# Attention in two passes over half the keys, with seven block products in place of eight

**Profile.** How to read it: one execution, slowest core, us unless ns; L and a number is a source line. 1 busy time by engine, 2 the same in 40 slices (tenths; PEclk the granted TensorE clock), 3 DMA queues, 4 the chain that set the end, 5 groups by cost and what they waited for, 6 DMA issues and landing times.

```text
span 1086.7 us, 16412 instructions; the slowest of 8 cores (1084.2 to 1086.7 us)
## 1 busy us (share of the span) xinstructions
PE 1061.8 (98%) x4988; PEld 483.5 (44%) x4988; DVE 651.8 (60%) x1398; ACT 316.6 (29%) x565; POOL 276.9 (25%) x244
## 2 busy tenths in 40 slices
PE   5999999999999999999999999999999999999996
PEld 4444444444444444444444444444444444444443
DVE  6176434335555555555555677666666665788876
ACT  4434343222222222222222213333333333122222
POOL 4000000101111111111111112665565556235250
PEclk9999999999999999999999999999999999999998
DMA  9968989923434444444443372253233324834333
GB/s 210 215 150 205 196 137 177 187 40 88 88 87 88 88 87 88 88 88 88 88 88 87 88 129 46 40 86 52 39 49 55 54 40 61 153 96 137 117 117 116
DMA packets 173349, 112.23 MB, mean 103 GB/s; under 512 B 146512, under 2 KB 150608, under 8 KB 173264
## 3 DMA queue, kind: packets, MB, share of 16 engines
q1 hardware_dynamic: 151680, 64.77, 28.3%
q0 software_dynamic: 20288, 41.95, 20.9%
q10 hardware_dynamic: 1296, 4.46, 1.4%
HBM read 83.89 MB, written 16.78 MB: 93 GB/s over the span
## 4 chain that ended last, share of the span: by engine, by line
PE 74%; DMA 8%; SPq 7%; DVE 6%; issue 3%; POOL 1%; DVEq 0%; ACT 0%; ACTq 0%; POOLq 0%
PE ps L815 20%; PE ps L728 19%; PE ps L709 18%; PE ps L890 6%; DMA xs<-x 5%; PE ps L886 5%; SPq L423 5%; PE ps L811 3%; DMA wjT_sb<-wjT 2%; SPq L389 2%; PE ps L821 2%; DMA wdT<-wdT 1%; DVE xn L1217 1%; DVE st L1200 1%; DVE st L1202 0%
## 5 line engine op out<-in xcount | busy, mean ns | idle before, releaser
L709 PE MATMUL ps<-s_FM,eT 128*128 128x512 bf16 x1024 | 223.8, 379 | 0.9 <-DVE S_sb L1263 0.9
L728 PE MATMUL ps<-s_tok,pT 128*128 128x512 bf16 x1024 | 223.5, 379 | 0.0
L709 PEld LDWEIGHTS ps<-s_FM,eT 128*128 128x128 bf16 x1024 | 100.2, 98 | 121.8 <-issue 1.3
L728 PEld LDWEIGHTS ps<-s_tok,pT 128*128 128x128 bf16 x1024 | 100.1, 98 | 120.9
L974 ACT ACTIVATE S_sb<-S_sb,nmx 128x1024 bf16<-128x1024 f32 x64 | 72.7, 1136 | 214.9 <-DVE nmx L1272 214.9
L1263 DVE TENSOR_SCALAR_CACHE_REDUCE S_sb<-ps 128x1024 f32<-128x1024 f32 x64 | 78.3, 1223 | 57.3 <-PE ps L709 49.3
L692 PE MATMUL ps<-xnT,wspT_sb 128*128 128x512 bf16 x448 | 97.2, 379 | 0.0
L1464 DVE TENSOR_TENSOR tmp<-tmp,ps 128x512 f32<-128x512 f32 x88 | 56.6, 684 | 57.9 <-POOL tmp L580 46.1
L815 PE MATMUL ps<-u_x,wraw 128*128 128x512 bf16 x352 | 90.0, 379 | 0.0
L815 PE MATMUL ps<-xn2T,wsum 128*128 128x512 bf16 x352 | 79.6, 379 | 0.0
L580 POOL TENSOR_TENSOR tmp<-tmp,tmp 128x512 f32<-128x512 f32 x44 | 62.5, 1450 | 50.7 <-ACT tmp L1014 50.7
(11 more groups left out here) (137 smaller groups left out, 1317.5 us busy)
## 6 DMA issues: line engine op xcount, KB each, us to landing
xs<-x SPq DMA_DIRECT2D x24, 512.0 KB, 6.0
xr<-x POOLq DMA_DIRECT2D x16, 512.0 KB, 5.5
x_sc<-xr POOLq DMA_DIRECT2D x16, 512.0 KB, 2.9
x1b<-x_sc SPq DMA_DIRECT2D x16, 512.0 KB, 3.9
out<-ob SPq DMA_DIRECT2D x15, 512.0 KB, 3.9
wraw<-wg POOLq DMA_DIRECT2D x24, 256.0 KB, 6.9
wraw<-wu POOLq DMA_DIRECT2D x24, 256.0 KB, 7.6
wdT<-wdT POOLq DMA_DIRECT2D x12, 512.0 KB, 10.9
```

The lines of the kernel that those rows point to most:

```text
L709: mm = pe.matmul(bank(2 * slot + half), e_t[:, j, cols], s_FM[:, j, m0:m0 + 512], start=(j == 0), stop=(j == KC - 1))
L728: mm = pe.matmul(bank(pv_bank(t) + nb), pT[:, m, :], s_tok[:, m, nb * 512:(nb + 1) * 512], start=(m == 0), stop=(m == NT - 1))
```

**Old kernel.**

| | before |
|---|---|
| median of 3 timed runs | 1089.06 us |
| lowest to highest | 1086.8 to 1121.75 us |
| the profiled execution | span 1086.7 us (the cores: 1084.2 to 1086.7 us) |
| granted TensorE clock, mean of the profiled core | 0.995 of full speed |
| PE busy | 1061.8 us (98%), 4988 matmuls |
| VectorE, ScalarE, GpSimd busy | 651.8, 316.6, 276.9 us |
| DMA | 112.23 MB, mean 103 GB/s |
| 0 to 20 us: PE busy | 8.28 us |
| 20 to 200 us: PE busy | 178.31 of 180 us |

**Reference program.**

```python
# layer norm without weights, then the attention block
s = einsum('bnd,od->bno', ln(x), W_spin) + b_spin          # 4096 x 1024 per batch entry
g = mean(s, axis=1) @ W_global.T                           # one row per batch entry
e = einsum('bnd,od->bno', s, W_J)
p = softmax(einsum('bnd,bmd->bnm', e, s) / sqrt(1024))     # 4096 x 4096
x = x + ln(tanh(beta * (s + g + p @ s)))
# then the gated network on 3072 hidden channels, int32 weights times 1/127
x = x + ln((silu(ln(x) @ wg.T) * (ln(x) @ wu.T)) @ wd.T)
```

**Modification.** Scores and values now go by pairs of query tiles (256 queries) and in two passes of 2048 keys. A chunk of scores (256 queries by 1024 keys) is a product of 2 x 2 blocks made from seven block products of 4 matmuls each (8 block products, 32 matmuls, before); the sums of blocks that they need are made by VectorE for the keys and by GpSimd for the queries. The values of the first pass (256 queries by 2048 keys by 1024 channels) are made in the same way from seven products of 8 matmuls; those of the second pass stay plain. The outputs of the products are put together by copies on ScalarE, sums on GpSimd and sums and maxima on VectorE, in one or two steps per bank of 512 columns. Only the first 2048 keys are formed before the first pass; the other 2048 are formed between the passes, from normalised inputs that went through DRAM. The queries go to DRAM and come back pair by pair, then with their block sums for the second pass. The first pass normalises its probabilities by its own row sums and stores its output to DRAM; the second rescales it and adds its own. The statistics of the two layer norms behind the tanh come from sums and squares on ScalarE. Buffers of the gated network lie elsewhere in SBUF; its products are unchanged.

```diff
...
-              [("e", 0), ("e", 1), ("s", 2), ("s", 3), ("s", 4), ("e", 2),
-               ("s", 5), ("s", 6), ("s", 7), ("e", 3)] for h in range(2)])
+              [("e", 0), ("e", 1), ("s", 2), ("s", 3), ("e", 2), ("e", 3)]
+              for h in range(2)])
...
+        def k_operand(c, m):
+            return {1: s_X[:, c, 0], 6: s_X[:, c, 1], 7: s_X[:, c, 2],
+                    2: k_quarter(c, 0, 0), 3: k_quarter(c, 0, 1),
+                    4: k_quarter(c, 1, 0), 5: k_quarter(c, 1, 1)}[m]
...
+            def e_load(n):
+                sl = n % 2
+                if n < 2:
+                    sp.wait_ge(d_es[0], 32)
+                    sp.wait_ge(p_q, q_done(2 * (n - 2) + 1, 6))
+                if n < NP:
+                    sp.wait_ge(d_es[(n // 2) % 2], 32 * (n // 4 + 1))
+                    if n >= 2:
+                        sp.wait_ge(d_ef[sl], 16 * (n // 2))
+                    sp.dma_start(out=e_r[sl][:], in_=e_sc[n]
+                                 ).then_inc(d_e[sl], 16)
+                else:
+                    sp.wait_ge(d_ef[sl], 16 * (NP // 2))
+                    sp.dma_start(out=e_all[sl][:], in_=ef_sc[n - NP]
+                                 ).then_inc(d_e[sl], 16)
+            def e_store(n):
+                sp.wait_ge(l_es, 5 * (n + 1))
+                sp.dma_start(out=ef_sc[n], in_=e_all[n % 2][:]
+                             ).then_inc(d_ef[n % 2], 16)
...
+            for k in range(NPT, NX):
+                xn_transpose(k)
+                if k + XAHEAD < NX:
+                    x_load(k + XAHEAD)
+                if k == NA - 1:
+                    stok_first(0)
+            stok_first(1)
+            ln_load(0)
+            e_load(0)
+            e_load(1)
...
+            def e_sum(n, m):
+                raw, ext = e_r[n % 2], e_x[n % 2]
+                a11, a12 = raw[:, 0:4, 0:P], raw[:, 4:8, 0:P]
+                a21, a22 = raw[:, 0:4, P:2 * P], raw[:, 4:8, P:2 * P]
+                gp.wait_ge(d_e[n % 2], 16 * (n // 2 + 1))
+                if m == 7:
+                    gp.wait_ge(l_es, e_sum_done(n, 5))
+                if m == 6:
+                    gp.wait_ge(l_es, e_sum_done(n, 2))
+                out, in0, in1, op = {
+                    1: (ext[:, 0], a11, a22, ALU.add),
+                    2: (ext[:, 1], a21, a22, ALU.add),
+                    5: (ext[:, 2], a11, a12, ALU.add),
+                    6: (a21, a21, a11, ALU.subtract),
+                    7: (a12, a12, a22, ALU.subtract)}[m]
+                gp.tensor_tensor(out=out, in0=in0, in1=in1, op=op
+                                 ).then_inc(l_es, 1)
+            def score_sum(k):
+                gp.wait_ge(a_qc, 3 * k + 2)
+                gp.tensor_tensor(out=cq[1][:], in0=cq[1][:], in1=cq[0][:],
+                                 op=ALU.add).then_inc(l_q, 1)
+            def score_rest(k, t):
+                gp.wait_ge(l_q, 3 * k + 1 + t)
+                gp.wait_ge(v_ev, 4 * k + 1 + t)
+                done = S_sb[:, t, k % 2, 512 * (1 - t):512 * (2 - t)]
+                gp.tensor_tensor(out=cq[t][:], in0=cq[1][:], in1=done,
+                                 op=ALU.subtract).then_inc(l_q, 1)
...
+            gp.wait_ge(d_stok[0], 128)
+            gp.wait_ge(d_stok[1], 128)
+            for g in range(2):
+                gp.dma_start(
+                    out=s_sc[8 * g:8 * g + 8].rearrange("t p d -> p t d"),
+                    in_=s_tok[:, 8 * g:8 * g + 8, :]).then_inc(d_ssc, 16)
+            for n in range(2):
+                for m in E_SUMS:
+                    e_sum(n, m)
+            e_stage(3)
+            for i in range(NP + 2):
+                if i < NP:
+                    score_sum(2 * i)
+                    score_rest(2 * i, 0)
+                    score_rest(2 * i, 1)
+                if i >= 2:
+                    p_sum(i - 2, 7)
+                    p_sum(i - 2, 6)
+                    value_sum(i - 2)
+                if i < NP:
+                    score_sum(2 * i + 1)
+                    score_rest(2 * i + 1, 0)
+                    score_rest(2 * i + 1, 1)
+                if 2 <= i + 1 < NP:
+                    for m in E_SUMS:
+                        e_sum(i + 1, m)
...
+            def scores(k, products):
+                n, c = k // 2, k % 2
+                for m in products:
+                    if m == 3:
+                        if k == 0:
+                            pe.wait_ge(a_ev, N_GRP)
+                        elif k == 2 * NP:
+                            pe.wait_ge(a_ev, N_GRP + 32)
+                        else:
+                            pe.wait_ge(v_ev, 4 * k - 3)
+                        pe.wait_ge(d_e[n % 2], 16 * (n // 2 + 1))
+                    elif k >= 1 and m == 4:
+                        pe.wait_ge(v_ev, 4 * k - 2)
+                    elif k >= 1 and m == 1:
+                        pe.wait_ge(v_ev, 4 * k - 1)
+                    elif m == 5:
+                        pe.wait_ge(a_qc, 3 * k + 1)
+                    elif m == 2:
+                        pe.wait_ge(a_qc, 3 * k + 2)
+                    elif m in (7, 6):
+                        pe.wait_ge(a_qc, 3 * k + 3)
+                    if n % NP == 0 and m not in (2, 5):
+                        pe.wait_ge(v_ks, k_sum_done(n // NP, c, m))
+                    if n < NP and m in E_SUMS:
+                        pe.wait_ge(l_es, e_sum_done(n, m))
+                    eo, ko = e_operand(n, m), k_operand(c, m)
+                    for j in range(4):
+                        if m in (3, 4, 1):
+                            mm = pe.matmul(bank(out_bank(m)), eo[:, j, :],
+                                           ko[:, j, :], start=(j == 0),
+                                           stop=(j == 3))
+                        else:
+                            mm = pe.matmul(bank(out_bank(m)), eo[:, j, :],
+                                           ko[:, j, :], start=False,
+                                           stop=(j == 3),
+                                           skip_group_check=True)
+                    mm.then_inc(p_q, 1)
+            def values(r, products):
+                for m in products:
+                    if m == 3:
+                        pe.wait_ge(d_pT[0][0], 16 * (r + 1))
+                        if r >= 1:
+                            pe.wait_ge(a_o1, 2 * r - 1)
+                    elif m == 4:
+                        pe.wait_ge(d_pT[1][1], 16 * (r + 1))
+                        if r >= 1:
+                            pe.wait_ge(a_o1, 2 * r)
+                    elif m == 1:
+                        pe.wait_ge(v_ps, p_sum_done(r, 1))
+                        if r >= 1:
+                            pe.wait_ge(v_cv, 4 * r - 1)
+                    elif m == 5:
+                        pe.wait_ge(a_vc, 3 * r + 1)
+                        pe.wait_ge(v_ps, p_sum_done(r, 5))
+                    elif m == 2:
+                        pe.wait_ge(a_vc, 3 * r + 2)
+                        pe.wait_ge(v_ps, p_sum_done(r, 2))
+                    elif m == 7:
+                        pe.wait_ge(a_vc, 3 * r + 3)
+                        pe.wait_ge(l_p, 2 * r + 1)
                     else:
+                        pe.wait_ge(l_p, 2 * r + 2)
+                    if r == 0 and m not in (2, 5):
+                        pe.wait_ge(v_ts, t_sum_done(m))
+                    po, to = p_operand(m), t_operand(m)
+                    for j in range(8):
+                        if m in (3, 4, 1):
+                            mm = pe.matmul(bank(4 + out_bank(m)), po[:, j, :],
+                                           to[:, j, :], start=(j == 0),
+                                           stop=(j == 7))
+                        else:
+                            mm = pe.matmul(bank(4 + out_bank(m)), po[:, j, :],
+                                           to[:, j, :], start=False,
+                                           stop=(j == 7),
+                                           skip_group_check=True)
+                    mm.then_inc(p_v, 1)
+            def other_keys(b, groups):
+                for c in groups:
+                    g = N_GRP + 8 * (b - 4) + c
+                    if (b, c) == (4, 0):
+                        pe.wait_ge(v_ev, 8 * NP)
+                    elif g - N_GRP >= 4:
+                        pe.wait_ge(a_ev, g - 3)
+                    if c == 0:
+                        pe.wait_ge(d_xgT[b - 4], XG0 + 64)
+                    for i in range(KC):
+                        mm = pe.matmul(bank(c % 4),
+                                       wspT[:, i, c * P:(c + 1) * P],
+                                       xgT[b - 4][:, i, :], start=(i == 0),
+                                       stop=(i == KC - 1))
+                    mm.then_inc(p_grp, 1)
+            def other_values(r, t, nb):
+                if nb == 0:
+                    if r == 0 and t == 0:
+                        pe.wait_ge(v_cv, 4 * NP)
```

(173 more changed lines are left out.)

1209 lines of the change are left out of this document (859 added, 350 removed).

**Outcome.** New time over old: 1.2317, so slower.

| | before | after |
|---|---|---|
| median | 1105.40 us (4 runs, 1086.80 to 1188.56) | 1340.83 us (4 runs, 1336.79 to 1431.69) |
| time after / time before | | 1.2317, 95% interval 1.2285 to 1.2349 |
| profiled execution | 1086.7 us | 1337.6 us |
| matmuls, PE busy | 4988, 1061.8 us | 4796, 1092.1 us |
| granted TensorE clock of that core | 0.995 | 0.916 |

The ratio leaves out runs in which the cores of one die show a lower granted clock and a longer time, which happens to either kernel. 192 matmuls are gone as counted, yet PE (TensorE) is busy 30 us longer, and it is idle 245.5 us (1337.6 less 1092.1) where it was idle 24.9 us.

The account below looks back on a forecast made before the run. TensorE was taken to bound the attention, busy 439.13 of 440 us. The terms summed as 1089 - 42 + 3 + 16 + 5 + 4 = 1075 us; with overlapping waits the likeliest was 1071 us, range 1050 to 1093.

Parts of the forecast that it names:

- The 42 us of matmuls taken away: Attention's scores and first-pass values: 192 matmuls of 218.5 ns fewer, 42 us of pure TensorE work gained.
- It fits, if with little room, so the steady part should keep most of the gain.: First pass, per pair: GpSimd's sums, some 20 us, fit beside TensorE's 112 matmuls, 24.5 us, keeping most of the gain.
- 3 us for the first pairs: First two pairs of either pass, no values to hide behind: chain 6.4 us against 6.1 us of matmuls; 3 us lost.
- 16 us at the start: Start of first pass: busy DMA, queries' reload and ten GpSimd block sums precede the first score; 16 us lost.
- 5 us at the turn: Turn between the two passes: a loss of 5 us.
- 4 us behind the last pair: Longer tail behind the last pair: a loss of 4 us.
- The strongest way to the other side: In-order queues of VectorE and GpSimd hold up each of 16 pairs by 4 us, giving 1135 us; chance 0.13.

Follow-up runs that it names:

- run 267: Not a follow-up run: "run" is a verb here; the network's block products last 267 us in both the kernel before and the changed kernel.

**Why the prediction was wrong.**

The forecast was 1071 us, 1050 to 1093, and the change took 1340.83 us, 1.23 times the time before.

**The cause of the outcome.** TensorE, dense before, waits for the other engines throughout the attention: it was idle 24.9 us and is idle 245.5 us, and after the waits its matmuls run at a lower clock. From the first score to the network 275 us are lost, 166 us of them between the row maxima of the two passes. The scores now come out of a chain over four engines (a copy, GpSimd sums, a VectorE sum), whose links share in-order queues with the finishing work of earlier pairs: exp, softmax weights, tanh, two layer norms. These queues close into a ring, and a pair (256 queries, timed from one row maximum to the next) takes as long as the ring: 40.2 us in the second pass, for 24.9 us of matmuls. For the second pass runs show it. With every instruction kept, the scores taken first in GpSimd's and VectorE's queues and the core's own s reloaded earlier, its pairs took 31.1 us (35.0 us without VectorE's order). With plain scores there and the order as it was they took 31.3 us, and the kernel 1242.39 us although TensorE had 64 matmuls more. With the scores first and GpSimd's sums of the field cut to 8 of 1024 columns, so that most of two additions is left out, they took 27.7 us. For the first pass, 31.2 us a pair, it is only argued from its trace: VectorE waits there 45.5 us for transposes of the probabilities and GpSimd 73.6 us for VectorE, but new orders brought 30.6 us at best and 32.4 us at worst. What closes its ring stays open. So does the 56 us loss behind the last pair: GpSimd waits there 45.5 us for the reload of s, but with that reload issued earlier and GpSimd's new order the stretch still took 102 us (773.7 to 876.1) in place of 107 us (807.8 to 914.9).

**The 42 us of matmuls taken away.** Right: 4988 became 4796, and the network behind goes as before (its block products run 267 us in both). It is the one term that is a gain.

**"It fits, if with little room, so the steady part should keep most of the gain."** This step failed. It set GpSimd's 20 us of sums in a pair of the first pass against TensorE's 24.5 us and took work that fits to be work that hides. GpSimd was in fact busy 120.9 of 218 us, VectorE 130.4 us, ScalarE 82.2 us, none near its limit, and the pairs took 31.2 us. Busy time per engine bounds a pair from below; in the second pass, what set it was the links from one row maximum to the next, with each queue's other work between them, as the runs above show. For the second pass, where fields and norms stand in the same queues, no sum was made at all; it lost 108 us between its first and last row maximum.

**The named losses: 3 us for the first pairs, 16 us at the start, 5 us at the turn, 4 us behind the last pair.** Their places were right, their sizes not, and the last two by far. The start lost 14 us up to the first score and 15 us up to the first row maximum, which is the first pair, without values; the turn lost 38 us and the end 56 us. At the turn the key sums, the assembly and the reload of the queries with their block sums take most: with plain scores in the second pass, which has none of these, it was 35 us shorter.

**The clock, which no term had.** Before, the granted clock was 0.995 and now 0.916: 0.98 up to the first score, 0.92 in the first pass, 0.86 in the second, 0.73 behind it, and 0.99 in the network. TensorE has two levels, 2.4 and 1.2 GHz; after a wait of 6.74 us four matmuls took 1.86 us, 465 ns each, against 218.6 ns in a dense stretch, and the granted clock of that stretch (646.00 to 647.86 us) was 0.50, which is the lower level. The Trainium skill ("TensorE: Matmul & The Clock Gate", section "HAM oscillation — how this bites in real kernels") says that waits which recur in each step throttle TensorE again in each; in this pair the trace agrees, with its 0.50. In all, matmuls slower than 218.6 ns make 65 us of the 275 us lost, so each wait costs more than its length.

**The strongest way to the other side.** The mechanism was named, in-order queues of VectorE and GpSimd that hold up each pair, with 4 us per pair and 1135 us, and given 0.13 for slower. Its price was three times too small: (58 + 108) us over 14 intervals is 11.8 us per pair. It was not priced by walking the chain through one pair of the second pass, for which the trace of before had the terms: copies of 0.6 us, GpSimd sums of 1.45 and 2.1 us, exps of 1.1 us and inverse roots of 12 dependent instructions, which stand between two row maxima.

**What to carry to other kernels.**

When a change puts a chain over several engines in place of one instruction, add up the chain from one step of the loop to the same step of the next, with everything that stands ahead of each link in its queue, and compare that with TensorE's work per step; busy times that fit say nothing about it. Let what TensorE waits for stand first in each queue, but measure it: here VectorE's new order gave 4 us per pair with the block products and nothing with plain scores (31.3 and 32.2 us). Compare the steps of the loop and not the kernel's time alone, which can hide 15 us of a gain behind another stage's clock. A block product that saves an eighth of the matmuls needs queues that can take its sums in time: in this kernel's network TensorE stays busy 414.85 of 424 us beside them, and where they interleave with a softmax and two norms it does not.

**What the runs showed of the hardware.**

VectorE instructions on two elements a partition can last nearly as long as the GpSimd sum beside them: 1.13, 1.98 and 2.12 us against sums of 1.26, 2.12 and 2.36 us, and 0.16 us without. It hits single-input int32 instructions (the first two) as well as those with two inputs, and cutting GpSimd's sums of the field to 8 columns brought such an int32 step's mean from 780 to 169 ns. The Trainium skill ("SBUF — State Buffer", section "Who interferes with whom") has VectorE and GpSimd share a pair of ports as an exclusive lock, by issue order; the trace agrees, and it shows that the smallest instruction pays the rest of the whole sum. In the kernel before, the inverse roots' steps of the attention took 0.15 to 0.16 us, though GpSimd made a sum of 2.1 us per tile there too: that one ran beside other work of VectorE (at 318.36 us, beside a copy of scores out of PSUM and a statistics instruction).

The network did not run at the same clock on all cores. With the scores first in the second pass, cores 4 and 5 had a granted clock of 0.81, between the two levels, from 860 to 940 us, with TensorE busy all of the 80 us and 307 matmuls done, while core 0 had 1.00 and did 363. Their block products took 276 us where the other six cores took 261.6 us. The same came to one pair of neighbouring cores, 4 and 5 or 6 and 7, in three more of the profiled runs, for 10 to 12 us, and to none in the others, among them the kernel before, the changed kernel and the one with plain scores alone. What brings it on is not shown.
